# A grouped 1x1 convolution with GELU on eight cores: tiles of 1024 columns in place of 4096

## The edit

A tile becomes 1024 columns wide. A core then has 64 tiles, each a contiguous DRAM block of [128, 1024], moved by one 512 KB DMA of 128 rows of 4 KB. The slots become 48, which is the same SBUF space. The stretches hold the same bytes: 48 loads, 32 stores, 16 loads, 32 stores. `CHUNKS`, the chunks of a tile, falls from 4 to 1, so a store waits for one GELU, and the matmuls wait for a load at each chunk. The inputs are laid out in DRAM by tile ahead of the launch, so the layout follows `TILES` and `WIDE`.

```diff
-WIDE = 4096
+WIDE = 1024
 TILES = COLUMNS // WIDE
-SLOTS = 12
+SLOTS = 48
...
-EMPTIED = 8
+EMPTIED = 32
 REFILLED = TILES - SLOTS
```

## The computation

```python
xr = jnp.transpose(x, (0, 2, 3, 1)).reshape(B, H, W, CB, CD)
out = jnp.einsum('bhwij,ijk->bhwik', xr, wc)
out = out.reshape(B, H, W, C).transpose(0, 3, 1, 2)
return jax.nn.gelu(x + out, approximate=False)
```

## The kernel as it stood

| | value |
|---|---|
| median time | 206.14 us |
| the profiled execution's own time | 206.58 us |
| its span on the slowest core | 205.3 us |
| spans of the eight cores | 202.6 to 205.3 us |
| TensorE matmul busy | 137.6 us (67%) |
| VectorE busy | 78.4 us (38%) |
| ScalarE busy | 68.8 us (34%) |
| DMA, mean over the span | 327 GB/s |
| packets of SyncE's queue | 4608, 67.11 MB, 96.3% of 16 engines' span |

### One profiled run, no edit

How to read it: one execution, slowest core, us unless ns; L and a number is a source line. 1 busy time by engine, 2 the same in 40 slices (tenths; PEclk the granted TensorE clock), 3 DMA queues, 4 the chain that set the end, 5 groups by cost and what they waited for, 6 DMA issues and landing times.

```text
span 205.3 us, 966 instructions; the slowest of 8 cores (202.6 to 205.3 us)
## 1 busy us (share of the span) xinstructions
PE 137.6 (67%) x256; PEld 57.8 (28%) x256; DVE 78.4 (38%) x64; ACT 68.8 (34%) x65; POOL 0.2 (0%) x4
## 2 busy tenths in 40 slices
PE   0069999999999999999999100009999999000000
PEld 0034444444444444444443000004444443000000
DVE  0007564656556564656556200002456555200000
ACT  0006545455454545455454300000454554300000
POOL 0000000000000000000000000000000000000000
PEclk9999888888888888888888755555788888755555
DMA  4999999999999999999999999999999999999992
GB/s 143 283 308 303 364 319 329 351 342 332 338 351 345 311 350 405 377 358 351 361 345 351 361 275 220 342 316 313 303 284 431 370 358 348 348 338 361 348 377 89
DMA packets 4756, 67.23 MB, mean 327 GB/s; under 512 B 528, under 2 KB 656, under 8 KB 656
## 3 DMA queue, kind: packets, MB, share of 16 engines
q1 hardware_dynamic: 4608, 67.11, 96.3%
q10 hardware_dynamic: 144, 0.07, 0.2%
HBM read 33.62 MB, written 33.55 MB: 327 GB/s over the span
## 4 chain that ended last, share of the span: by engine, by line
PE 67%; another core or an unknown queue 12%; DMA 5%; DVE 1%; ACT 1%; issue 0%; DVEq 0%; ACTq 0%
PE products L95 67%; DMA weights<-wc 5%; DVE slots L107 1%; ACT slots L117 1%; DVEq L106 0%; ACTq L116 0%
## 5 line engine op out<-in xcount | busy, mean ns | idle before, releaser
L95 PE MATMUL products<-slots,weights 128*128 128x512 f32 x256 | 137.6, 711 | 37.3 <-DMA slots<-x 25.2
L107 DVE TENSOR_TENSOR slots<-products,slots 128x1024 f32<-128x1024 f32 x64 | 78.4, 1225 | 97.9 <-PE products L95 97.9
L117 ACT ACTIVATE slots<-slots 128x1024 f32<-128x1024 f32 x64 | 67.5, 1057 | 91.7 <-DVE slots L107 91.5
L95 PEld LDWEIGHTS products<-slots,weights 128*128 128x128 f32 x256 | 57.8, 227 | 116.1 <-issue 116.1
L117 ACT ACT_TABLE_LOAD x1 | 1.3, 1283 | 16.9 <-DVE slots L107 16.9
L35 POOL MEMSET const-uint8-127<- 128x1 uint8 x1 | 0.1, 102 | 0.0
L35 POOL MEMSET const-bfloat16-1.0<- 128x1 bf16 x1 | 0.1, 101 | 0.0
L35 POOL MEMSET const-float32-0.0<- 128x1 f32 x1 | 0.1, 99 | 0.5 <-issue 0.5
L35 POOL MEMSET const-float32-1.0<- 128x1 f32 x1 | 0.1, 98 | 0.0
## 6 DMA issues: line engine op xcount, KB each, us to landing
slots<-x SPq DMA_DIRECT2D x16, 2048.0 KB, 51.4
out<-slots SPq DMA_DIRECT2D x16, 2048.0 KB, 55.5
weights<-wc ACTq DMA_DIRECT2D x1, 64.0 KB, 10.8
```

Source lines behind the costliest of these rows:

```text
L95: last = nc.tensor.matmul(products[:, n % PSUM_SLOTS, bank:bank + BANK], weights[:, :], cells(t, k * CHUNK + bank, BANK), start=True, stop ...
L107: nc.vector.tensor_tensor(cells(t, k * CHUNK, CHUNK), products[:, n % PSUM_SLOTS, :], cells(t, k * CHUNK, CHUNK), ADD).then_inc(sum_ready, 1)
L117: nc.scalar.activation(cells(t, k * CHUNK, CHUNK), cells(t, k * CHUNK, CHUNK), GELU).then_inc(gelu_ready, 1)
```

## On the chip

Slower: a run takes 1.0% more time than it did.

The changed kernel takes 207.90 us (median of 5 runs, 207.17 to 208.45), against 206.14 us before (median of 5 runs by then, 205.63 to 206.57): ratio 1.0100, 95% interval 1.0074 to 1.0125. It is slower by 1.8 us. The profiled execution took 207.72 us, and the spans of its cores are 202.6 to 206.2 us (before 202.6 to 205.3 us).

What follows compares the result with a forecast made beforehand. The prediction took the kernel to be bound by its one DMA queue. From 206.1 us it took 2 us for loads and 1 us for end and turn, added 1.9 us for requests: 205.0 us, range 200.5 to 210.5 us.

Steps and rivals of the forecast that it cites:

- Rows of 4 KB may spread reads better; 2% of the loads, 2 us: In the loads at 339 GB/s: 4 KB rows may spread reads better, gaining 2% of roughly 100 us, 2 us.
- The queue is the bound, and nothing that TensorE gains matters: One DMA queue, full throughout: weights and TensorE's first refilled tile come sooner, but that ends nothing earlier, no gain.
- TensorE's wait before its first refilled tile: TensorE at the refill: its 25.00 us pause should shrink, as requests ahead in the queue are four times smaller.
- 96 more requests cost 0.02 us each, 1.9 us: On the DMA queue: 96 added requests, each with completions on all 16 engines, cost an estimated 0.02 us each, 1.9 us.
- The uneven end and the slow turn may give 1 us: At 200 to 202 us and the 220 GB/s turn: each may shorten by about 0.5 us.
- The other side: Each completion or 4 KB row start idles its DMA engine: 0.05 us per added request, about 211 us; slower had chance 0.33.

## Afterwards

### Why the prediction was wrong

Forecast were 205.0 us and a faster kernel; measured were 207.9 us and 1.0% slower. The direction was wrong. The range of 200.5 to 210.5 us held the time, in part by luck: the small contiguous requests gave back 0.6% that was not in the account.

**The main cause.** Rows of 4 KB make four times as many data packets, and the loads run slower for it. The kernel before with nothing changed but its rows broken into 4 KB packets took 1.24% more (2.6 us, timed side by side on one chip), and broken into 8 KB packets 0.37% more. The same shows in small requests. Two kernels with 128 requests of one contiguous 512 KB block each differ in the rows: with 16 KB rows the ratio to the kernel before is 0.9941, with 4 KB rows 1.0065, again 1.24% apart. These two were timed on two chips, each against the kernel before. In their traces the loads run at 333.5 and 325.2 GB/s in the mean of the cores, and the stores at 363.4 and 360.5. The DMA engines' share in the loads is 1.00 for both, so the cost is inside the packets' time and not a gap between requests. What inside an engine or the memory makes it was not tried.

**"Rows of 4 KB may spread reads better; 2% of the loads, 2 us"** is the step that failed, by its sign. The argument was that loads at 339 GB/s stood below stores at 362, so loads had room. On the chip of the forecast the loads did not gain 2% but lost 0.6%: 334.0 before and 332.1 GB/s after between 8 and 76 us, in the mean of the cores. Where the rows were changed alone they cost 2.6 us. A gain of over half the foreseen size does exist, with another origin. Requests of 512 KB that each read one contiguous block, with 16 KB rows, took 0.59% less than the kernel before, 1.2 us. The prediction put the rows and the small contiguous requests into one term, and so missed that they pull against each other.

**"The queue is the bound, and nothing that TensorE gains matters"** was right. The weights landed 4.6 us sooner and TensorE began sooner, and the kernel ended later. That TensorE's wait before its first refilled tile would shrink was wrong (25.2 us before, 26.3 us after), and it cost nothing.

**"96 more requests cost 0.02 us each, 1.9 us"** was not borne out. With 16 KB rows and 128 requests that each take every fourth row of the old blocks, the kernel took 0.22% more, 0.46 us. That is for the requests and the new order of rows together. With 128 contiguous requests it was faster than with 32. So no run isolates a price per request. The median completion packet takes 9 ns on its DMA engine; 96 of them make 0.9 us if nothing overlaps them, an estimate and half of the forecast.

**"The uneven end and the slow turn may give 1 us"** gave next to nothing. Between 118 and 128 us, where stores give way to loads, the mean over the cores rose from 258.5 to 266.6 GB/s, which is 0.08 MB or about 0.2 us. The end did shorten, but not where it counts. From 196 us to its last instruction a core took 7.9 us before and 8.4 us after in the mean, for 1.31 and 1.85 MB. Less the time of those bytes at 360 GB/s that is an estimated 4.2 and 3.3 us. On the slowest core the same estimate gives 3.8 and 4.1 us, and the cores' spans lay 2.7 us apart before and 3.6 us after.

**The other side** was named as a moment lost at each completion or each start of a 4 KB row, with 211 us. The second half of it is nearest to what happened, though the engines were not seen empty. It was priced by the 96 added requests, and the price belonged to the 768 more data packets of each engine, at about 3.4 ns (2.6 us / 768). Its 4.8 us is nearly twice the 2.6 us measured.

**The sum.** Two steps lead from the kernel before to the changed one: rows of 4 KB, +1.24%, and contiguous requests of 512 KB, -0.59%. They make +0.65%, and the changed kernel measured 1.0065 on a third chip. That closes better than its parts are known, since each has an interval of about 0.27%. The kernel halfway, with 8 KB rows and contiguous requests of 1 MB, fits too: 0.37% for its rows would leave 0.58% gained by its requests, for its 0.9979. On the first chip the change cost 1.00%, and why more there stays open. There, too, most of the lag arose in the first loads: 0.46 MB of the 0.57 MB that a core was behind at 196 us in the mean. Of the 1.8 us about 0.24 us lay outside the cores' spans (1.28 us before, 1.52 us after, in the profiled executions).

### What to carry to other kernels

When a kernel is bound by its DMA queue, cut requests without cutting rows: here 512 KB requests with 16 KB rows, each from one contiguous DRAM block, beat both the 2 MB requests of before (ratio 0.9941) and the same requests with 4 KB rows (1.0065). The two ratios are from two chips, and the gain is 0.6%. Price three things one by one before such a change: packets by row length, the number of requests, and whether a request's rows lie together in DRAM. And read a rate over a whole stretch and all cores: a window of 20 us on one core showed a loss of 4% here where the stretch showed 0.6%. Earlier data for an engine that wasn't the bound was worth nothing here.

### What the runs showed of the hardware

- The load rate depended on the order of addresses, the store rate hardly. With 4 KB packets and busy engines throughout (share 0.99 to 1.00 in the loads), the loads ran at 325.2 GB/s when a request was one contiguous block of 512 KB, 319.6 when it reached into four such blocks, and 310.6 when it took every fourth 4 KB of a 2 MB block. The stores ran at 360.5, 361.8 and 365.2 GB/s. The three traces are from three chips. The Trainium skill, "HBM Reference", Specifications (TRN2), gives about 358 GB/s to a core whose neighbour streams too. The stores here are slightly above that level and the loads below it.
- The Trainium skill, "DMA: Bandwidth & Descriptors", Specifications, names 512 B as the least transfer at line rate. Here rows far above that size still had a price for loads: 4 KB packets were 1.24% slower over the kernel than 16 KB packets, and 8 KB packets 0.37%.
- The Trainium skill, "DMA: Bandwidth & Descriptors", Bandwidth, advises DMAs of 1 MiB or more, for at least 75% of peak. In the full queue of this kernel 128 requests of 512 KB took 0.22% more than 32 of 2 MB at the same row length when they took every fourth row, and 0.59% less when each was contiguous. So in this queue the size of a request was by itself no reason for 1 MiB, and the measurement decides.
- A fixed 0.25 us lies outside the spans. The time less the slowest core's span was 1.27 to 1.30 us in the mean for each kernel with 966 instructions and 1.53 to 1.57 us for each with 1050 to 1218. What in the launch makes that step was not tried.
